# Pair weights loaded in gather-paced pieces, chunk 14 for chunk 8 among the batch-on-partition pairs, fills four groups ahead

### Which function is being tuned?

```python
e = jnp.stack([tbl_0[ids[:, 0]], ..., tbl_31[ids[:, 31]]], axis=1)      # 512 x 32 x 64
rows, cols = np.triu_indices(32, k=1)                                    # 496 pairs
p, q = e[:, rows, :], e[:, cols, :]
pij = jnp.einsum('bpe,dpe,bpd->bp', p, kernel, q)                        # 512 x 496
z = pij @ W.T + b                                                        # 512 x 256
h = jnp.maximum(jnp.concatenate([z, dense_ctx], 1) @ W_top1 + b_top1, 0)
h = jnp.maximum(h @ W_top2 + b_top2, 0)
y = h @ W_top3
```

### What was edited?

`FAR` holds chunk 14 in place of chunk 8. Chunk 8 then has eight groups and chunk 14 ten, where they had four and fourteen; the number of groups, side units, reductions, matmuls and bytes stays. The first groups of chunks 9 to 14 move back by four (chunk 14: from 62 to 66; chunk 15 stays at 76). `LEAD` goes from 5 to 4, which binds for chunks 11 to 15 alone. `SIDE_AT` ends one group earlier. So the turns stand at other places of PE's order; behind how many groups and side units:

| turn of chunk | 8 | 9 | 10 | 11 | 12 | 13 | 14 | 15 |
|---|---|---|---|---|---|---|---|---|
| before: groups, side units | 19, 2 | 22, 4 | 27, 6 | 32, 8 | 40, 11 | 48, 15 | 57, 19 | 71, 25 |
| after: groups, side units | 19, 2 | 26, 5 | 31, 8 | 37, 10 | 45, 14 | 53, 17 | 62, 21 | 72, 26 |

The four DMAs of 256 KB for slices 0 and 1 are gone; all 16 slices come in pieces of 64 KB, 128 in all, piece p behind gather k = 8 + 80p/128. PE waits for eight pieces of every slice.

```diff
-FAR = [0, 1, 8, 9, 10, 11, 12, 13]
+FAR = [0, 1, 9, 10, 11, 12, 13, 14]
...
-LEAD = 5
+LEAD = 4
...
-SIDE_AT = [15 + 71 * m // (SIDE_UNITS - 1) for m in range(SIDE_UNITS)]
+SIDE_AT = [15 + 70 * m // (SIDE_UNITS - 1) for m in range(SIDE_UNITS)]
...
-PIECES_FROM, GATHERS_AHEAD = 2, 8
+GATHERS_AHEAD = 8
...
-            for s in range(PIECES_FROM):
-                if s == 1:
-                    sp.wait_ge(filled, 1)
-                for half in range(2):
-                    n = (2 * s + half) * KS * P
-                    sp.dma_start(k_sb[half * EMB:(half + 1) * EMB, KS * s:KS * (s + 1), :].rearrange("p g m -> p (g m)"),
-                                 kern[:, n:n + KS * P]).then_inc(k_in[s], 16)
-
-            pieces = [(s, e) for s in range(PIECES_FROM, SLICES) for e in range(0, P, P // PIECES)]
+
+            pieces = [(s, e) for s in range(SLICES) for e in range(0, P, P // PIECES)]
...
-                        pe.wait_ge(k_in[s], 16 * (2 if s < PIECES_FROM else PIECES))
+                        pe.wait_ge(k_in[s], 16 * PIECES)
```

### What did one profiled run look like?

One profiled execution on the slowest core, in us unless ns is written; L12 is line 12 of the kernel. 1 busy time (PEld: TensorE's weight loads), 2 busy tenths in 40 slices (PEclk: granted clock), 3 DMA queues, 4 the chain that ended last, 5 costly groups with the idle time before them and its releaser, 6 DMA issues.

```text
span 256.6 us, 4466 instructions
## 1 busy us (share of the span) xinstructions
PE 236.2 (92%) x1254; PEld 91.6 (36%) x1254; DVE 183.5 (72%) x205; ACT 174.1 (68%) x1110; POOL 136.9 (53%) x197
## 2 busy tenths in 40 slices
PE   7778789999999397949999999999999999999996
PEld 3433445233332132322243332333333233333474
DVE  2999995867778175845797878988888798860130
ACT  3867777032169908973989989998999969841121
POOL 5766988888888888888888878300000000000000
PEclk9799999999999779988999999999999999999999
DMA  6294232333333233333332321370000000000000
GB/s 163 67 278 117 69 82 61 75 85 88 76 82 82 74 89 77 74 82 76 84 83 72 83 70 25 78 251 3 1 1 3 1 0 3 1 0 0 3 0 0
DMA packets 11035, 16.43 MB, mean 64 GB/s; under 512 B 5166, under 2 KB 5810, under 8 KB 11010
## 3 DMA queue, kind: packets, MB, share of 16 engines
q1 hardware_dynamic: 7768, 12.97, 18.0%
q0 software_dynamic: 3072, 3.15, 6.6%
q10 hardware_dynamic: 170, 0.03, 0.1%
HBM read 16.13 MB, written 0.00 MB: 63 GB/s over the span
## 4 chain that ended last, share of the span: by engine, by line
PE 55%; POOL 26%; DMA 14%; issue 4%; ACT 0%
PE t_ps L439 22%; POOL gathered L339 18%; DMA gathered<-in_tbl,ids_sb 13%; PE sum_ps L460 12%; PE t_ps L414 9%; POOL rest_sb L346 8%; PE t_ps L505 3%; PE tp_ps L467 1%; PE t_ps L514 1%; PE t_ps L467 1%; PE tp_ps L393 1%; PE t_ps L443 1%; DMA ids_sb<-in_ids 1%; PE t_ps L447 1%; PE tp_ps L514 1%
## 5 line engine op out<-in xcount | busy, mean ns | idle before, releaser
L570 ACT ACTIVATE side_prod<-side_prod 128x64 f32<-128x64 f32 x512 | 122.6, 241 | 25.6 <-DVE side_prod L660 21.4
L673 DVE TENSOR_TENSOR prod<-t_ps,x_sb 128x1024 f32<-128x1024 f32 x88 | 104.2, 1216 | 30.2 <-PE t_ps L440 25.7
L339 POOL DMA_INDIRECT gathered<-in_tbl,ids_sb x96 | 94.7, 986 | 25.4 <-issue 13.6
L570 ACT ACTIVATION_READ_ACCUMULATOR side_prod<-side_prod 128x1 f32 x512 | 95.9, 187 | 0.0
L439 PE MATMUL t_ps<-x_sb,k_sb 64*128 64x512 f32 x176 | 92.1, 635 | 0.2
L440 PE MATMUL t_ps<-x_sb,k_sb 64*128 64x512 f32 x176 | 92.2, 635 | 0.0
L439 PEld LDWEIGHTS t_ps<-x_sb,k_sb 64*128 64x128 f32 x176 | 31.0, 193 | 47.5 <-issue 30.8
L460 PE MATMUL sum_ps<-prod,sel_sb 128*32 128x512 f32 x368 | 44.3, 598 | 0.0
L660 DVE TENSOR_TENSOR side_prod<-t_ps,gathered 128x1024 f32<-128x1024 f32 x32 | 38.9, 1216 | 7.1 <-PE t_ps L416 5.4
L346 POOL MEMSET rest_sb<- 128x380 f32 x96 | 42.1, 438 | 0.1
L416 PE MATMUL t_ps<-k_sb,x_sb 64*128 64x512 f32 x64 | 33.9, 610 | 0.0
(11 more groups left out here) (66 smaller groups left out, 171.3 us busy)
## 6 DMA issues: line engine op xcount, KB each, us to landing
k_sb<-in_kern SPq DMA_DIRECT2D x112, 64.0 KB
gathered<-in_tbl,ids_sb POOLq DMA_INDIRECT x96
k_sb<-in_tbl SPq DMA_DIRECT2D x5, 280.0 KB
k_sb<-in_kern SPq DMA_DIRECT2D x4, 256.0 KB
w_sb<-in_w SPq DMA_DIRECT2D x2, 512.0 KB, 5.2
k_sb<-in_tbl SPq DMA_DIRECT2D x3, 224.0 KB
w_pairs_sb<-in_w_pairs SPq DMA_DIRECT2D x1, 512.0 KB, 3.6
ctx_sb<-in_ctx_rows SPq DMA_DIRECT2D x1, 192.0 KB, 6.0
```

What stands on the lines that cost most here:

```text
L339: pool.indirect_dma_start(gathered[:, gathered_slot(n), t, f * EMB:(f + 1) * EMB], None, tables[field], bass.IndirectOffsetOnAxis(ap=ids_s ...
L570: one = act.activation(part, part, ACT.Copy, accum_out=side_sums[:, t, 16 * k + n:16 * k + n + 1])
L673: dve.tensor_tensor(prod[:, g % PROD_RING], t_ps[:, u % T_RING], q, ALU.mult).then_inc(prod_ready, 1)
```

### How fast was the old version?

| | |
|---|---|
| Median of three runs (lowest, highest) | 259.27 us (256.65 to 260.71) |
| Profiled execution, its own time | 258.45 us |
| Its span, first to last instruction | 256.6 us, so 1.85 us lie around it |
| Mean granted TensorE clock | 0.973 |
| Busy: PE, DVE, ACT, POOL | 236.2, 183.5, 174.1, 136.9 us |

### What was expected?

The prediction took the gathers' pace to bound the kernel up to chunk 11 and PE after it. 13.8 - 0.5 - 0.5 = 12.8 us gained, from 259.27 to 246.5 us, range 243.0 to 251.5 us.

### Did it help?

New time over old: 0.968, so faster.

The changed kernel takes 250.27 us (median of 4 executions, 248.12 to 251.0) against 259.05 us for the kernel before beside it (256.65 to 260.71): ratio 0.968, 95% interval 0.958 to 0.978. The forecast was 246.5 us with a range of 243.0 to 251.5 us: the sign and the range held, but the gain is 8 to 9 us and not 12.8. The time lies above the forecast proper (243 to 248.5 us, chance 0.72) and in rival 1 (248.5 to 253 us, 0.20), into which the range had been stretched.

The account below looks back on a forecast made before the run.

Parts of the forecast that it names:

- forecast proper: Whole kernel: later turns and earlier gathers recover nearly all the excess, giving 243 to 248.5 us; chance 0.72.
- rival 1: Turn of chunk 11: gathers still bound it, wait 3.2 us, clock may fall; 249 to 251 us, range 248.5 to 253, chance 0.20.
- the excess of 13.82 us: Runs around turns of chunks 9 to 11: too long by 7.10, 1.70 and 5.02 us; 9.69 idle, rest mainly lower clock.
- PE's walk: PE's new order at undisturbed run lengths: turns of chunks 9, 10 and 11 come at 89.8, 99.8 and 109.9 us.
- Slices 0 and 1 in pieces: Early gathers 5 to 10: without the four large DMAs 3.0 us earlier (bounds 0 and 4.1), gather 63 landing at 110.2 us.
- Earlier gathers cost DVE: One-hot rows before the first group: a dozen slow by 0.08 us each, groups start 0.5 us later (bounds 0 and 0.9).
- ACT's copies and the rest of the wait at chunk 11: First groups behind ACT's copies, tightest at chunk 10, plus wait left at chunk 11: 0.5 us lost, bounds 0 and 2.
- The pieces' own weights: Slice 0 complete near 34 us, slice 1 near 42; both hide behind the picks, PE never idle on weights.
- The low clock: Clock 0.50 at 87.76 to 93.20 us, after a 4.53 us wait; expected 1.00 from 83 to 120 us.
- Rival (3): Side sums on ACT: at 4.8 us each instead of 3.82, ACT bounds the kernel, slower at 267 us; chance 0.03.
- The sum: Whole kernel: 13.8 less 0.5 for DVE and 0.5 for copies and wait, 12.8 us gained, median 246.5 us.

Follow-up runs that it names:

- e2: The changed kernel's order of chunks and turns, with the four large DMAs for slices 0 and 1 of the kernel before: 249.58 us, ratio 0.968 to the kernel before.
- e9: The changed kernel with `LEAD` back at 5, keeping chunk 14 in place of 8 and the pieces: 250.69 us, ratio 0.968 to the kernel before.
- e12: The changed kernel with three gathers in flight from gather 24 on and all weight pieces behind gathers 8 to 40: 246.4 us, ratio 0.955 to the kernel before.
- e1: The changed kernel's pieces with the old order (`FAR` with chunk 8, `LEAD` 5): 256.07 us, ratio 0.990 to the kernel before.
- e5: The changed kernel unchanged, one more execution for a second trace: 249.48 us.
- e10: The changed kernel with the old `FAR` list (chunk 8, not 14), keeping `LEAD` 4 and the pieces: 255.72 us, ratio 0.990 to the kernel before.
- e6: The kernel before unchanged, one more execution for a second trace: 260.0 us.
- e4: The changed kernel with three gathers in flight instead of two throughout: 252.63 us, ratio 0.981 to the kernel before.
- e7: The changed kernel with three gathers in flight from gather 24 on, two until then: 250.94 us, ratio 0.984 to the kernel before.
- e8: The changed kernel with three gathers in flight from gather 24, 64 pieces spread to gather 62 and the rest behind: 251.68 us, ratio 0.983 to the kernel before.
- e11: The changed kernel with all 128 weight pieces set behind gathers 8 to 40, two gathers in flight: 251.69 us, ratio 0.975 to the kernel before.
- e3: The changed kernel with 64 pieces spread over gathers 8 to 62 and 64 over gathers 63 to 94: 247.52 us, ratio 0.959 to the kernel before.

### Why was the prediction right, and where it was not?

**What bounds the kernel, and the excess of 13.82 us: right.** All that was gained came out of these runs, e2 and e9 show that the order of work brought it, and in e12, where the turns hardly wait, they are down to the lengths that the prediction took from later runs of the same kind.

**PE's walk: right.** Turns 10 and 11 stand ready at 101.60 - 2.38 = 99.22 and 113.62 - 2.12 = 111.50 us. The walk had 99.8 and 109.9; the second, less the 2.38 us that the first waited, is 109.12. In e12 the turns come at 89.59, 99.73 and 110.03 us, against 89.8, 99.8 and 109.9.

**"Slices 0 and 1 in pieces", 3.0 us earlier at gather 63: wrong, and this is the step that failed.** Measured: 0.41 us later in the profiled pair, 0.8 us earlier on the mean of the traces. Two things were mistaken. The first is the size at the start. The full stretch of the DMA engines was taken for nearly the whole reason of the late gathers 5 to 10; with it gone, gather 7 still waits 1.00 us for gather 5, gather 8 still takes 3.85 us, and gather 10 comes 1.58 us earlier in the pair and 1.1 us on the mean. The second is that this advance was carried to gather 63 unchanged, with nothing taken for gathers that land late on the way. The 1.83 us that were left at gather 22 are lost in the pair to 9 waits for landings, 4.6 us, between gathers 23 and 63, where the kernel before has 3 and 1.3 us: a step of 1.62 us against 1.57. How much of that the pieces do is open: over the traces the mean step with pieces is 1.59 us and with the large DMAs 1.58. e12 shows the pace without such waits: 107.52 - 44.03 = 63.49 us for 41 gathers from 22 to 63, 1.55 each.

So the forecast's own rival (1) took place: in place of its wait of 3.2 us at chunk 11 the turns of chunks 10 and 11 wait 2.38 and 2.12 us, with 1.44 us of low clock behind the second, and its 249 to 251 us hold the 250.27. Its reason, that the tables held the early gathers up, is not shown: landings of 3.5 us and more go on long after the tables are in. And the range held the time through the room that it had left for this rival, not through the step on slices 0 and 1.

**"Earlier gathers cost DVE", 0.5 us: the size came out on the mean, the reason is not shown.** Nine one-hot rows take 3.33 us and sixteen 7.00 us, 0.37 and 0.44 each, as before:

```profile
16.20 3.33 DVE L644 TENSOR_SCALAR pair_sums<-ids_bc,iota_sb 125x512 bf16<-125x512 f16 x9
...
32.28 7.00 DVE L644 TENSOR_SCALAR pair_sums<-ids_bc,iota_sb 125x512 bf16<-125x512 f16 x16
```

The first group is 0.49 us earlier in this pair, but 43.99 to 44.10 us in four other traces with pieces at or near this pace (e1, e5, e9, e10), against 43.71, 43.89 and 42.90 with the large DMAs (before, e2, e6): 0.4 us later on the mean, with a scatter of 1 us. The rows did not slow down in the pair (57 of them at 483 ns on the mean, 488 before); they did in e4 (504 ns), where three more gathers than before are issued ahead of 43 us and the first group stands 1.95 us later. By the rule that an operation of GpSimd and a DVE operation in a 2-port mode exclude each other for the whole instruction (the Trainium skill, SBUF — State Buffer, "Who interferes with whom") the prediction had worked out 3 us for two more gathers; only one more came ahead of 43 us here, and in e4 three more cost less than that.

**ACT's copies and the rest of the wait at chunk 11, 0.5 us with bounds 0 and 2: the copies cost nothing, the rest was 5.97 us.** No group waits for a copy; what the term held for the wait was far too little, for the reason just given. **The pieces' own weights: right.** In none of the traces does PE wait for weights behind 43 us; slice 0 has landed at 31.75 us in the changed kernel, 11 us ahead of the first group.

**The low clock: half right.** It was expected to go with the waits; it fell to 0.50 behind one of 2.12 us, and in e5, behind one of 2.47 us, it did not (mean granted clock 1.0 for the whole execution). Rival (3), ACT as the bound, did not occur: no wait of PE for a side sum is recorded.

**The sum.** With 6 us of loss left in place of the 1 us that the two terms of 0.5 us stood for, 13.8 becomes 8.3. e12, which removes the waits that the pieces were to remove, measures 246.4 us, where the forecast had 246.5. Its span is 243.2 us, the 256.6 of before less 13.4 of the 13.82 us. So the excess was sized rightly, and only the means to recover it was misjudged; that e12 meets the forecast's time by another means, a third gather in flight, is no confirmation of that means.

### What carries over to other kernels?

When a chain of transfers is limited by how many are in flight, a head start at its beginning can be lost again further on; look for the waits along the whole chain, and compare the landing time with the number in flight times the issue pace, before an advance is carried to its end. An order of work that puts more ahead of the last wait is worth that work (here seven units and a reduction, 8.6 us, against 8.4 us measured), as long as the wait is still there. And when a wait is gone but the time is not, look at the stretches between equal marks: here e7 has no wait left, yet equal work takes 9.35 instead of 8.2 us.

### What did the runs show of the hardware?

**Gathers that land late, and what moves beside them.** On the chain of the changed kernel gathers take 2.48 to 4.77 us to land; in the kernel before gather 5 takes 5.77 us, in the full stretch. The traffic as a whole does not tell which gather is late: gather 8 took 3.85 us at a DMA share near 0.13, gather 63 took 2.48 us beside pieces at a share of 0.44. A small part of the traffic does. The DMA queue that the page of the profile lists as queue 8, instruction, moves ten packets of 16 KB in a run. In the changed kernel, while gathers run, such packets start at 21.1, 40.4, 63.2, 86.3, 115.5, 135.9 and 163.7 us, and each falls between issue and landing of a late gather: 8 (3.85 us), 19 (3.88), 33 (3.62), 47 (3.58), 65 (3.47), 77 (3.98) and 94 (3.67). These are the seven longest landings from gather 8 on. In the nine traces with two gathers in flight and weights beside them to the end (all but e4, e7, e8, e11 and e12), 74 gathers from 8 on have such a packet start from 0.2 us ahead of their issue to 2 us behind it; the median of their landings is 3.24 us, against 2.31 us for the 589 gathers with no instruction packet there. No run moved these packets, so that they make the gathers late is likely, and not shown.

The Trainium skill (DMA: Bandwidth & Descriptors, "Anatomy of one DMA — SWDGE (gpsimd) path") fits such a transfer with 2.0 us and its bytes over 436 KB per us; for the 32 KB of a gather that is an estimate of 2.1 us. By that no gather would ever wait with two in flight at a pace of 1.55 us. The trace differs, with 21 waits and the landings above, and the measurement decides.

**Units that come late without a wait in the records.** With three gathers in flight and pieces of 64 KB beside them, runs were 0.3 to 1.8 us too long in e4, e7 and e8 (in the run of e7 shown above, the first unit behind the reduction is late), only from 87 us on. With two in flight there was at least one such run each in e3 and e5, 0.9 and 1.0 us too long; without pieces behind 83 us (e12) there was none. The Trainium skill (SBUF — State Buffer, "Who interferes with whom") has it that a DMA never contends with a compute engine. Nothing here decides that, as the way by which the delay arises is not shown: no wait of PE for weights is recorded, part of the idle time of e4 is put to "issue", and in e7 the matmuls are recorded without a gap though DVE starts late. Weights that were not there and ACT's sums are ruled out above; which resource it is was not tried and stays open.
